# Decoder layer on one core: routing rows stacked in bf16, a separate last x1, row masks laid by ScalarE in groups 1 and 2, a new order of steps

### Which function is being tuned?

```python
x = layernorm(x + attn(x))                 # 32 heads of 16, x is (8, 128, 512)
# cross attention: 32 query heads, 8 key/value heads, additive mask
scores = einsum('bsgrd,btgd->bgrst', xq, xk) / sqrt(16) + mask
x = layernorm(x + softmax(scores) @ ctx)
# feed-forward with signed weights and 8 routing weights for each token
routing = softmax(x @ gate_w.T)            # (tokens, 8)
in_scale, out_scale = routing @ in_channel_scale, routing @ out_channel_scale
x = layernorm(x + (x * in_scale) @ sign(weight).T * out_scale + bias)
```

### What was edited?

The routing weights (8 numbers for each token, f32) are split into bf16 parts: `es` holds high, high, high, middle, middle, low at a pitch of 16, GpSimd makes them (VectorE in the last group), and one bf16 transpose turns them into 96 rows `rT`. The scales are split at the start on GpSimd (new steps `C0.cs`, and `C0.csd` for six DMA copies) and lie in `cs6` as the parts high, middle, low, high, middle, high. The steps `is` and `os` are then bf16 matmuls over 96 rows where they were f32 matmuls over 8. The last group's `x1` has its own place, over `wL`. Groups 1 and 2 get `sm` steps: ScalarE copies the mask into the score bank, the score matmuls add to it, and VectorE takes one maximum over the bank; in group 0 VectorE still adds the mask, and writes to a tile `masked` of its own where it wrote over `x2`. `rc` is no longer over `xr`. `ORDER` and `UNREAD` are new: `UNREAD` has 84 entries in sum where it had 150.

```diff
-    C0.w:0 A0.xt:0 A0.xt:1 C0.small A0.lc C0.vs B0.cp:0 C0.w:1 C0.w:2 C0.w:3 C0.w:4 A0.q:0 A0.q:1 A0.v:1 A0.ldq:0
-    A0.q:2 A0.q:3 A0.ldk:0 A0.ldk:1 A0.ldq:1 A0.v:0 A1.xt:0 A1.xt:1 B0.ctx:0 C0.ow C0.mask A1.q:0 A1.q:1 A0.s:0,0
...
+    C0.w:0 C0.w:1 C0.w:2 C0.w:3 C0.w:4 A0.xt:0 B0.cp:0 B0.cp:1 C0.sign A0.xt:1 C0.cs C0.csd C0.ow C0.small A0.q:0
+    C0.vs A0.q:1 B0.ctx:0 A0.ldq:0 A0.v:1 A0.q:2 A0.ldq:1 A0.q:3 A0.lc A0.v:0 A1.xt:0 A1.xt:1 A0.ldk:0 A0.ldk:1
+    C0.swt:2 C0.swt:3 A1.q:0 A1.q:1 C0.vb A0.s:0,0 A0.s:0,1 A0.s:0,2 A0.s:0,3 A0.s:0,4 A0.xb A0.s:0,5 C0.swt:1
...
-        icf = sb("icf", [E, H], F32)
-        ocf = sb("ocf", [E, H], F32)
+        cs6 = sb("cs6", [RR, 2, H], BF16)
+        masked = sb("masked", [P, 8 * P], BF16)
-        rT = sb("rT", [E, TOK], F32)
+        es = sb("es_parts", [P, GB, 6, PITCH], BF16)
+        er = sb("er", [P, GB, E], F32)
+        rT = sb("rT", [RR, TOK], BF16)
-        rc = at("rc", [P, P], F32, xr)
+        rc = sb("rc", [P, P], F32)
+        x1_last = at("x1_last", [P, GB, H], F32, wL)
+        def x1_of(i, b):
+            return (x1_last if i == NG - 1 else x1)[:, b, :]
...
+                elif thread == "C" and name == "csd":
+                    sp.wait_ge(cs_split, 4)
+                    for k, c in enumerate((0, 1, 2, 0, 1, 0)):
+                        sp.dma_start(cs6[k * PITCH:k * PITCH + E], cs_parts[:, c]).then_inc(cs_stacked, 16)
...
+            def split_routes(i, b):
+                rb.wait_emptied(pool, i, "rt", b)
+                if i == 0:
+                    pool.wait_ge(ld_zeros, 1)
+                pool.tensor_copy(es[:, b, 0:3, 0:E], el[:, b, :].rearrange("p (o e) -> p o e", o=1).broadcast_to([P, 3, E])).then_inc(route_split[b], 1)
+                pool.wait_ge(route_split[b], 4 * i + 1)
+                pool.tensor_tensor(er[:, b, :], el[:, b, :], es[:, b, 0, 0:E], ALU.subtract).then_inc(route_split[b], 1)
+                pool.wait_ge(route_split[b], 4 * i + 2)
+                pool.tensor_copy(es[:, b, 3:5, 0:E], er[:, b, :].rearrange("p (o e) -> p o e", o=1).broadcast_to([P, 2, E])).then_inc(route_split[b], 1)
+                pool.wait_ge(route_split[b], 4 * i + 3)
+                pool.tensor_tensor(es[:, b, 5, 0:E], er[:, b, :], es[:, b, 3, 0:E], ALU.subtract).then_inc(route_split[b], 1)
...
+                elif thread == "B" and name == "rt" and i < LAST:
+                    split_routes(i, step[1])
+                elif thread == "C" and name == "cs":
+                    pool.wait_ge(ld_cs, 32)
+                    pool.tensor_copy(cs_parts[:, 0], cs_raw[:]).then_inc(cs_split, 1)
+                    pool.wait_ge(cs_split, 1)
+                    pool.tensor_tensor(cs_rest[:], cs_raw[:], cs_parts[:, 0], ALU.subtract).then_inc(cs_split, 1)
+                    pool.wait_ge(cs_split, 2)
+                    pool.tensor_copy(cs_parts[:, 1], cs_rest[:]).then_inc(cs_split, 1)
+                    pool.wait_ge(cs_split, 3)
+                    pool.tensor_tensor(cs_parts[:, 2], cs_rest[:], cs_parts[:, 1], ALU.subtract).then_inc(cs_split, 1)
...
-                    unread = x2[:, b, :].bitcast(BF16)
                     if g > 1:
                         rb.wait_emptied(dve, i, "s", b, g - 2)
-                    if i > 0:
-                        dve.wait_ge(out_stored[b], 16 * i)
+                    elif b > 0 or i > 0:
+                        rb.wait_emptied(dve, *((i, "s", 0) if b > 0 else (i - 1, "s", 1)), HT - 2 + g)
...
-                    rb.wait_emptied(pe, i, "rt", b)
-                    pe.transpose(dst[0:E, 0:P], el[:, b, :], idf[:]).then_inc(*rb.is_full(i, *step))
+                    pe.wait_ge(route_split[b], 4 * i + 4)
+                    pe.transpose(dst[0:RR, 0:P // 2].bitcast(BF16), es[:, b].rearrange("p c e -> p (c e)"), idb[:]).then_inc(*rb.is_full(i, *step))
...
-                        last = pe.matmul(dst[:, k * P:(k + 1) * P], icf[:, kt * P:(kt + 1) * P], rT[:, tokens(b)], start=k == 0, stop=True,
+                        last = pe.matmul(dst[:, k * P:(k + 1) * P], cs6[:, 0, kt * P:(kt + 1) * P], rT[:, tokens(b)], start=k == 0, stop=True,
...
-                    pe.matmul(dst[:], rT[:, tokens(step[1])], ocf[:], start=True, stop=True).then_inc(*rb.is_full(i, *step))
+                    pe.matmul(dst[:], rT[:, tokens(step[1])], cs6[:, 1, :], start=True, stop=True).then_inc(*rb.is_full(i, *step))
```

More of the change, by code:

```diff
@@ L30 @@
 NPART = 3
+PITCH = 16
+RR = 6 * PITCH
 SR = 6 * HD
@@ L61 @@
[L61 to L110, removed]
@@ new lines @@
+    A0.s:0,6 A0.s:0,7 C0.swt:0 A0.s:1,0 A0.s:1,1 A0.mt:0 A0.s:1,2 A0.s:1,3 A0.s:1,4 A0.s:1,5 A0.s:1,6 A0.s:1,7
+    A0.st:0,0 A0.st:0,1 A0.st:0,2 A0.pv:0,0 A0.st:0,3 A0.pv:0,1 A0.st:0,4 A0.mt:1 A0.pv:0,2 A0.pv:0,3 A0.st:0,5
+    A0.st:0,6 A0.pv:0,4 A0.st:0,7 C0.rows A0.ot:0,0 A0.pv:0,5 A0.pv:0,6 A0.pv:0,7 A1.ldq:0 A0.st:1,0 A0.st:1,1
+    B0.ldc:0 A0.ot:0,1 A0.st:1,2 A0.pv:1,0 A0.st:1,3 A1.lc A0.ct:0 B0.ctx:1 B0.ldc:1 A0.st:1,4 A0.pv:1,1 A0.pv:1,2
+    A0.pv:1,3 A0.st:1,5 A0.op:0 A0.st:1,6 A0.ot:1,0 A0.pv:1,4 A0.pv:1,5 C0.mask A0.st:1,7 A0.n1:0 A0.pv:1,6
@@ new lines @@
+    A0.pv:1,7 A1.ldq:1 B0.xt:0 B0.ldx:0 A0.ot:1,1 A1.q:2 A0.ct:1 A1.q:3 A0.op:1 A0.n1:1 A1.ldk:0 A1.ldk:1 A1.v:1
+    B0.s:0,0 B0.s:0,1 B0.s:0,2 B0.s:0,3 B0.s:0,4 B0.s:0,5 B0.xt:1 B0.s:0,6 B0.s:0,7 A1.v:0 A1.s:0,0 B0.mt:0 A1.s:0,1
+    A1.s:0,2 A1.s:0,3 A1.s:0,4 A1.s:0,5 A1.s:0,6 A1.s:0,7 B0.sd:0,0 B0.sd:0,1 B0.sd:0,2 B0.ldx:1 B0.st:0,0 A1.s:1,0
+    B0.st:0,1 B0.sd:0,3 B0.sd:0,4 A1.s:1,1 A1.s:1,2 B0.st:0,2 B0.st:0,3 B0.sd:0,5 B0.sd:0,6 B0.st:0,4 A1.mt:0
+    A1.s:1,3 A1.xb A1.s:1,4 A1.s:1,5 B0.pv:0,0 B0.st:0,5 A1.s:1,6 A1.s:1,7 B0.st:0,6 B0.s:1,0 B0.sd:0,7 B0.s:1,1
@@ new lines @@
+    B0.st:0,7 A1.st:0,0 A1.mt:1 B0.ot:0,0 A1.st:0,1 B0.s:1,2 B0.s:1,3 B0.pv:0,1 A1.pv:0,0 B0.s:1,4 B1.cp:0 A1.st:0,2
+    A1.st:0,3 B0.ot:0,1 A1.st:0,4 A1.pv:0,1 A1.pv:0,2 A1.pv:0,3 A1.st:0,5 A1.st:0,6 B0.s:1,5 B0.n2:0 B1.ctx:0
+    B1.ldc:0 A1.st:0,7 A1.pv:0,4 A1.pv:0,5 A1.st:1,0 B0.s:1,6 A2.xt:0 A2.xt:1 B0.cx:0 A1.st:1,1 A1.pv:0,6 B0.s:1,7
+    B0.rl:0 A1.pv:0,7 A1.st:1,2 B0.rt:0 B0.sd:1,0 A1.ot:0,0 A1.ot:0,1 A1.pv:1,0 A1.st:1,3 A1.pv:1,1 A1.pv:1,2
+    B0.rr:0 A1.pv:1,3 B0.sd:1,1 B0.sd:1,2 A1.st:1,4 A1.st:1,5 B0.mt:1 A2.q:0 A1.ct:0 B0.st:1,0 B0.st:1,1 B0.sd:1,3
@@ new lines @@
+    A2.q:1 A2.ldq:0 B0.st:1,2 B0.st:1,3 A1.op:0 B0.sd:1,4 B0.sd:1,5 B0.pv:1,0 B0.st:1,4 B0.st:1,5 B0.is:0 A1.n1:0
+    B0.os:0 A1.st:1,6 B0.ot:1,0 B1.xt:0 B1.ldx:0 B0.ff:0 B0.n3:0 B0.sd:1,6 B0.sd:1,7 B0.st:1,6 B0.st:1,7 A2.q:2
+    B0.pv:1,1 B1.cp:1 A1.pv:1,4 A1.pv:1,5 A1.st:1,7 A2.ldq:1 B0.ot:1,1 B1.sm:0,0 A2.lc B1.sm:0,1 B0.n2:1 A2.q:3
+    A2.ldk:0 A1.pv:1,6 A1.pv:1,7 B0.cx:1 B1.s:0,0 B1.s:0,1 B0.rl:1 A1.ot:1,0 B1.sm:0,2 B1.sm:0,3 B1.sm:0,4 B0.rt:1
+    A1.ot:1,1 B1.sm:0,5 B1.s:0,2 A2.ldk:1 B1.s:0,3 B1.s:0,4 A1.ct:1 B0.rr:1 B1.sm:0,6 B0.is:1 B1.s:0,5 B1.ctx:1
@@ new lines @@
+    B1.s:0,6 A1.op:1 B1.sm:0,7 B1.s:0,7 A2.v:0 A1.n1:1 A2.s:0,0 A2.s:0,1 B1.mt:0 B1.xt:1 A2.s:0,2 B1.ldc:1 B0.os:1
+    B0.ff:1 B1.sd:0,0 B1.sd:0,1 B1.sd:0,2 B1.st:0,0 B1.st:0,1 B1.st:0,2 B1.sd:0,3 A2.s:0,3 A2.s:0,4 A2.s:0,5
+    A2.s:0,6 B1.sd:0,4 B1.st:0,3 A2.s:0,7 B1.sd:0,5 B1.sd:0,6 B1.ldx:1 B1.st:0,4 B1.sd:0,7 A2.s:1,0 B1.pv:0,0
+    A2.s:1,1 A2.s:1,2 A2.mt:0 B1.st:0,5 A2.s:1,3 B1.st:0,6 B1.st:0,7 A2.s:1,4 A2.s:1,5 A2.xb B1.ot:0,0 A2.s:1,6
+    B1.sm:1,0 B1.sm:1,1 B1.sm:1,2 B1.pv:0,1 B1.s:1,0 B1.s:1,1 A2.st:0,0 A2.st:0,1 B2.cp:0 A2.st:0,2 B1.s:1,2
@@ new lines @@
+    B1.ot:0,1 B1.sm:1,3 B1.sm:1,4 A2.pv:0,0 A2.pv:0,1 A2.st:0,3 A2.st:0,4 B2.ctx:0 B2.ldc:0 B1.s:1,3 B1.sm:1,5
+    A2.v:1 B1.n2:0 A2.s:1,7 A3.xt:0 B1.cx:0 A3.xt:1 A2.pv:0,2 A2.pv:0,3 A2.st:0,5 A2.st:0,6 B1.s:1,4 B1.s:1,5
+    B1.rl:0 B1.sm:1,6 B1.sm:1,7 A2.mt:1 A2.pv:0,4 A2.pv:0,5 A2.st:0,7 B1.rt:0 B1.s:1,6 B1.s:1,7 A2.pv:0,6 A2.pv:0,7
+    A2.ot:0,0 A2.ot:0,1 B1.rr:0 A2.st:1,0 A2.st:1,1 B1.mt:1 B1.is:0 B1.os:0 B1.sd:1,0 B1.sd:1,1 B1.sd:1,2 A2.ct:0
+    A3.q:0 B1.st:1,0 B1.st:1,1 B1.st:1,2 B0.n3:1 A3.q:1 B1.sd:1,3 B1.sd:1,4 B1.sd:1,5 A2.op:0 A3.ldq:0 B1.st:1,3
@@ new lines @@
+    A2.pv:1,0 A2.st:1,2 A2.st:1,3 B1.st:1,4 B1.pv:1,0 A2.pv:1,1 A2.pv:1,2 A2.n1:0 A2.pv:1,3 B1.st:1,5 B2.xt:0
+    B1.ot:1,0 B2.ldx:0 B1.sd:1,6 B1.sd:1,7 A3.q:2 A2.st:1,4 B1.st:1,6 B1.st:1,7 B1.ff:0 B1.pv:1,1 B2.cp:1 A2.pv:1,4
+    A2.st:1,5 A2.st:1,6 A2.st:1,7 A3.ldq:1 B1.ot:1,1 B1.n2:1 A3.q:3 A3.ldk:0 A2.pv:1,5 A2.pv:1,6 B2.sm:0,0 A2.pv:1,7
+    B1.cx:1 B2.s:0,0 A2.ot:1,0 A2.ot:1,1 B2.sm:0,1 B2.sm:0,2 B2.sm:0,3 B1.rl:1 A3.ldk:1 B2.s:0,1 B2.s:0,2 B2.s:0,3
+    B2.sm:0,4 B1.rt:1 A2.ct:1 B2.sm:0,5 B2.sm:0,6 A3.v:1 B1.rr:1 B1.n3:0 B2.s:0,4 B2.s:0,5 B2.s:0,6 B2.ctx:1 B1.is:1
@@ new lines @@
+    A2.op:1 B2.sm:0,7 B2.s:0,7 A3.s:0,0 A3.s:0,1 A2.n1:1 A3.v:0 B2.mt:0 A3.s:0,2 A3.s:0,3 B2.xt:1 A3.s:0,4 B1.os:1
+    B1.ff:1 B2.sd:0,0 B2.sd:0,1 B2.st:0,0 A3.s:0,5 A3.s:1,0 A3.s:0,6 B2.sd:0,2 B2.sd:0,3 B2.st:0,1 B2.st:0,2
+    B2.st:0,3 B2.sd:0,4 B2.sd:0,5 B2.sd:0,6 A3.s:0,7 A3.s:1,1 B2.pv:0,0 A3.s:1,2 A3.s:1,3 B2.ldc:1 B2.ldx:1
```

(35 more changed lines are left out.)

66 lines of the change are left out of this document (33 added, 33 removed), and 22 rows, old and new, of the table UNREAD.

### What did one profiled run look like?

How to read it: one execution, slowest core, us unless ns; L and a number is a source line. 1 busy time by engine, 2 the same in 40 slices (tenths; PEclk the granted TensorE clock), 3 DMA queues, 4 the chain that set the end, 5 groups by cost and what they waited for, 6 DMA issues and landing times. The chain is left out here.

```text
span 354.9 us, 7999 instructions
## 1 busy us (share of the span) xinstructions
PE 330.6 (93%) x2835; PEld 242.5 (68%) x2835; DVE 250.1 (70%) x839; ACT 191.6 (54%) x387; POOL 132.1 (37%) x214
## 2 busy tenths in 40 slices
...
GB/s 269 369 162 175 246 217 5 100 208 179 235 161 36 14 35 173 229 170 144 166 86 17 28 171 163 210 155 85 134 7 37 2 166 111 85 6 0 3 0 59
DMA packets 26360, 42.77 MB, mean 121 GB/s; under 512 B 7469, under 2 KB 18361, under 8 KB 24017
## 3 DMA queue, kind: packets, MB, share of 16 engines
...
## 5 line engine op out<-in xcount | busy, mean ns | idle before, releaser
L752 ACT ACTIVATE pa<-bank_a 128x512 f32<-128x512 f32 x64 | 35.9, 601 | 15.0 <-PE bank_a L1206 13.4
L981 DVE CUSTOM_DVE_ANT_0 x<-bank_b,mraw 128x128 bf16<-128x128 f32 x192 | 42.2, 284 | 1.0 <-PE bank_b L1264 0.8
L890 DVE TENSOR_REDUCE nma<-bank_a 128x4 f32<-128x512 f32 x64 | 40.5, 681 | 1.6 <-PE bank_a L1189 1.2
L1095 PE MATMUL bank_a<-xH,wH 128*128 128x256 f32 x128 | 36.9, 289 | 0.6 <-DVE xL L871 0.6
L1096 PE MATMUL bank_a<-xL,wH 128*128 128x256 f32 x128 | 36.0, 281 | 0.0
L1097 PE MATMUL bank_a<-xH,wL 128*128 128x256 f32 x128 | 35.9, 281 | 0.0
L758 ACT ACTIVATE pb<-bank_b 128x512 f32<-128x512 f32 x54 | 30.0, 603 | 6.6 <-PE bank_b L1275 3.7
L881 DVE SCALAR_TENSOR_TENSOR qr<-bank_a,bqk,qkp 128x256 f32<-128x256 f32 x32 | 14.0, 478 | 24.7 <-ACT qkp L723 24.7
L628 POOL TENSOR_TENSOR qkp<-qr,qkp 128x512 bf16<-128x512 f32 x16 | 18.6, 1166 | 32.1 <-DVE qkp L886 32.1
L723 ACT ACTIVATE qkp<-bank_a,bqk 128x256 bf16<-128x256 f32 x32 | 13.4, 471 | 29.9 <-PE bank_a L1097 27.1
L743 ACT ACTIVATE bank_b<-mT 128x512 f32<-128x512 f32 x48 | 27.8, 608 | 2.4 <-DVE x2T L1051 1.1
...
## 6 DMA issues: line engine op xcount, KB each, us to landing
...
wraw<-in_L_attn_attn_qkvw_dram SPq DMA_DIRECT2D x2, 1024.0 KB, 8.9
...
```

Source lines behind the costliest of these rows:

```text
L752: act.activation(pa[:, n % NP, :], pa_bank(i, *step)[:], ACT.Exp, scale=HD ** -0.5).then_inc(*ra.is_empty(i, *step))
L890: dve.tensor_reduce(nma[:, b, 4 * j:4 * j + 4], pa_bank(i, *step)[:].rearrange("p (m t) -> p m t", m=KT), AX.X, ALU.max, negate=True).then ...
L981: last = dve.tensor_tensor_reduce(unread[:, part * P:(part + 1) * P], pb_bank(i, *step)[:, r * P:(r + 1) * P], mraw[:], -1.0, -LOWEST, ALU ...
L1095: pe.matmul(dst, lh, rh, start=kt == 0, stop=False)
```

### How fast was the old version?

| what | value |
|---|---|
| median of 3 runs | 356.85 us (354.39 to 359.33) |
| profiled execution: span | 354.9 us |
| busy PE / DVE / ACT / POOL | 330.6 / 250.1 / 191.6 / 132.1 us |
| PE busy at 0 to 40 us | 33.81 of 40 us, granted clock 0.91 |
| PE busy at 40 to 110 us | 65.84 of 70 us, clock 1.00 |
| PE busy at 110 to 180 us | 67.23 of 70 us, clock 1.00; DVE 54.67, ACT 40.81 |
| PE busy at 180 to 250 us | 68.87 of 70 us, clock 1.00; DVE 52.54, ACT 39.13 |
| PE busy at 250 to 300 us | 47.89 of 50 us, clock 1.00 |
| PE busy at 300 to 355 us | 46.95 of 55 us, clock 0.84 |
| row maximum with mask on DVE (L981) | 192 of 284 ns, and 192 reads of its result of 82 ns |
| row maximum of a whole bank on DVE (L966) | 676 to 680 ns |
| mask laid into a bank by ACT (L743) | 608 ns |
| DVE busy on L981 with its reads | 42.2 + 15.7 us |
| matmuls that nobody reads (L1109, L1117) | 140 and 40 |

### What was expected?

TensorE was taken to bound the middle, 110 to 250 us. From 357 us, 10.5 us for scale steps and 5 us for masks and unread matmuls came off, 8 us for the start went on: about 349.5 us, range 340 to 359.

### Faster or slower?

The edit cost 1.3% of the run time.

The changed kernel takes 361.03 us (median of 4 runs, 360.43 to 362.24) against 357.41 us of the kernel before in the same comparison: a ratio of 1.0126, 95% interval 1.0078 to 1.0175. It is slower by about 1.3%, where 2% faster was forecast, and the time lies outside the range of 340 to 359 us. The profiled execution has a span of 359.5 us, 4.6 us more than before.

What follows compares the result with a forecast made beforehand.

Steps and rivals of the forecast that it cites:

- the 8 us counted for the start: Kernel start: signs and output weights put ScalarE's first query piece at about 28.6 us, not 19.29; 8 us lost.
- 15.5 us forecast: Whole kernel: 10.5 us saved by shorter scale steps, plus 5 us for masks and unread matmuls.
- 1.2 to 1.7 us: TensorE's `is` and `os` steps: saving per sequence at 0.45 us or less for each new step.
- 1.5 us was counted: Last group: four small VectorE operations for each of two sequences give 1.5 us back from 3 us saved.
- the 5 us counted for masks and unread matmuls: Masks moved from VectorE to ScalarE, with 66 fewer unread matmuls: 5 us saved.
- The rival named: Start: 8 us scale split after its load, first query store 18 us later, saving eaten, 359 us; no separate chance.

### Why was the prediction wrong?

The forecast was 349.5 us; the kernel took 361.03 us, slower by 1.3% than before. The main cause is the front of the new order, all that stands ahead of the first cross-attention values: there the changed kernel is 16.3 us behind (121.70 against 105.36 us), and all that lies behind that point gains only 11.7 us. With the front of before put back, order and unread matmuls together, and nothing else undone but the place of the scale split, the kernel took 350.50 us, 10.5 us less.

- **The step that failed: the 8 us counted for the start.** It was argued that ScalarE reaches the first query piece 9 us late, behind the signs and the output weights, and that other projections hide little of that. The piece did start at 28.95 us where 28.6 us was forecast (19.29 us before). That was partly luck: ScalarE was free 0.28 us earlier and then waited for TensorE's projections, which a second delay had held as long. And the 9 us were the first of several delays and not their sum. VectorE's cast of that piece and two small operations behind it took 1.38, 1.44 and 1.44 us beside GpSimd's low half of the output weights, and GpSimd, with the scale split (22.05 to 28.6 us) and that half ahead of it, which the forecast named and gave no time, reached its part 12.1 us late (34.96 against 22.90 us). The store and load of the queries, then of the keys, follow one after another, and the first scores start 13.2 us late. By the first cross values it is 16.3 us. The term is twice its forecast.
- **The start is not the whole front.** With the steps of the first 60 us put back the first scores came at 45.12 us, 1.0 us behind before, and the kernel still took 361.86 us: by the first cross scores it was 12.0 us behind again (98.10 against 86.09 us). With f32 scales in that same order, so without the scale split and its six copies, it was 4.5 us behind there (90.56 us).
- **What was not read in the diff.** The new order also has VectorE work off all weight pieces before it splits the x transposes: TensorE sat 12.8 us before its first projection and its granted clock was 0.50 from 16 to 24 us, the lower of its two levels (1.2 GHz). With only the x transposes moved ahead again the kernel took 360.93 us, nothing measurable less, because ScalarE's line holds the same piece as long.
- **The gain was too high: 15.5 us forecast, 11.7 us found.** The matmuls shrank as forecast, 1.65 us for each sequence, 13.2 us in all, against 1.2 to 1.7 us. With the f32 routing put back, the start mostly as before, the kernel took 11.1 us more (372.96 against 361.86 us). In the last group VectorE's eight small operations of the split took 1.4 us, where 1.5 us was counted. Of the 5 us counted for masks and unread matmuls, no run tests the unread matmuls alone; without the masks on ScalarE in groups 1 and 2 the kernel took 2.6 us more, with overlapping intervals.
- **A term that was missing.** For groups 0 to 2 the sum counted only what the bf16 matmuls save and left GpSimd's split of the routes out. In the new order the wait for the split, VectorE's part of it included, costs TensorE 0.8 us; with the order and the unread matmuls of before throughout, and the bf16 routing kept, TensorE waited 9.5 us for it, and the kernel took 368.66 us. So the new order is at once what loses the time (its front) and what lets the routing pay (behind it).
- **The rival named came near the time, but not by its own path.** It had the start alone eat the saving, at 359 us, by a scale split of 8 us after its load and a first query store that slips by 18 us. Measured: a split of 6.6 us and a store that slips by 12.1 us (25.62 to 37.69 us), both less, and a longer time. Putting the first scores back to 45.12 us gained nothing.

What stays open: how much of the front's loss is the order and how much the lower clock, 0.72 from 56 to 80 us against 1.00 before. The new table has fewer unread matmuls there, and the run that put the front back took both back at once. Two kernels with the same steps up to the first cross scores, the start put back in both, had a clock of 0.60 and of 1.00 from 44 to 56 us, and reached that mark at 98.10 and 95.24 us; so there the clock is an estimated 3 of 12 us. Nor was a place for the scale split found that costs nothing: at the very start it stands ahead of the queries, behind the maxima of group 0 it and its copies delay the cross-attention store, and ahead of the first cross maxima it holds those for some 4 us.
